# A graph-attention edge stage with visits of eight chunks instead of four, written out

## The chip, the cores and the metric

The kernel runs on one core of one Trainium2 chip. Times are device microseconds of that core, from the start of the program to its end. TensorE is called PE, VectorE DVE, ScalarE ACT, GpSimd POOL and SyncE SP, as the profile calls them.

## The reference

A graph layer and a mixture-of-experts layer over 6250 nodes with 256 features, each added to its input after a layer norm. In the graph layer there are 206250 edges, sorted by their destination, and four heads of 64 features:

```
z  = einsum('ni,hid->nhd', layernorm(x), W)          # 6250 x 4 x 64
es = einsum('nhd,hd->nh', z, a_src);  ed = einsum('nhd,hd->nh', z, a_dst)
e  = es[src] + ed[dst];  e = where(e >= 0, e, 0.01 * e)
ex = exp(e - segment_max(e, dst)[dst])
alpha = ex / segment_sum(ex, dst)[dst]
x  = x + segment_sum(alpha[:, :, None] * z[src], dst)
```

The second layer picks the best two of 16 experts for each node, runs each node's row through these two (256 to 512 with a relu, and back to 256), adds the results with softmax weights, and ends in a norm with gamma and beta.

## The kernel before

The program has five stages. Stage a makes z with the two attention terms behind it (a row of 260 numbers for each node, `z_table` in DRAM) and the index tables. Stage b, the **edge stage**, sums the messages. Stage c normalizes, computes the gates and sorts the rows by expert. Stage d runs the experts. Stage e adds each node's two expert rows, normalizes and writes the output.

In the edge stage 128 edges are a *chunk* and `G` = 4 chunks a *group*; there are 1612 chunks in 403 groups. The nodes are 49 tiles of 128. A *visit* is one group seen from one tile: since edges are sorted, a group belongs to one tile or, at a border, to two, so there are 402 + 49 = 451 visits. Tables in SBUF, made in stage a, tell for each visit its group, its ring place and its tile. They are read by register loads at run time.

What is done for a visit, and by whom:

- POOL (`gather`, L615 to 620) waits until the message that last used a ring place is done (`b_msg`), and then issues one indirect DMA for each chunk, which reads the 128 source rows. The ring has `RING` = 8 places of one group.
- SP (L571 to 600) relays what has landed to the other engines, and loads `dst_bc`, the destinations of a pair of groups spread over all partitions, once the pair's places are free (`replace_pair`, L576 to 581).
- DVE makes the matrix `ST` of destinations (`make_ST`, L674), PE multiplies it with the node terms (`destination`, L830), ACT copies the gathered terms out of the ring (`open_group`, L791).
- DVE adds both, applies the slope, the shift and the clamp (`e_add` L688, `e_lrelu` L693, `e_shift` L699, `e_clamp` L706), ACT takes the exponent (`exponent`, L798 and L800), and puts the position of each edge's node in the tile beside it (`locate`, L781).
- DVE makes the matrix `S` of positions (`one_hot`, L680) and multiplies rows by weights (`message`, L748); this is what frees the ring place, unless a further visit needs the group.
- PE sums over the edges of a chunk (`weigh`, L841: one matmul in two passes for each chunk), and DVE adds the sum to the tile's accumulator in SBUF (`accumulate`, L762).

Each engine's order is fixed by hand. `pipeline` (L56) writes a software pipeline: step i runs stage s for visit i - lag(s). It writes out the first 16 steps, then a loop with eight steps in its body (`eng.Fori`, L73), then the rest. `AHEAD` = 6 is how many visits the terms run ahead of the end, `MSG_TO_ACC` = 2 how many visits accumulate stands behind the message. DVE's order in one step is: look up, e_add, make_ST, e_lrelu, accumulate, e_shift, one_hot, e_clamp, message. PE's is: destination, weigh. Since waits in the loop depend on the loop's counter, they compare a semaphore with a register. The whole stage lies in one more loop, over passes, which is for inputs whose exponents spread too far; with these inputs it runs once. Semaphores go on counting from pass to pass (`k * VISITS + ...`).

In stage c DVE makes five small constants before it normalizes the first tiles (L1049 to 1054); one of them needs an iota of POOL's. In stage e the ring of loaded rows has 8 places, the diagonal matrices of weights 2, and the sums 4 banks.

Of the kernel before, what the change touches and what calls it, by code (L numbers as in the profile page):

```python
# [30 lines left out]
ALU = mybir.AluOpType  # L31
# [3 lines left out]
P = 128  # L35
G = 4
RING = 8
# [7 lines left out]
MSG_TO_ACC = 2  # L45
BATCH = 3
# [3 lines left out]
AHEAD = 6  # L50
# [4 lines left out]
def pipeline(eng, count, unroll, head, stages, tail=0, rounds=None):  # L55
# [38 lines left out]
def gnn_moe_kernel(nc, E, x, x_turned, src_cols, dst_cols, dst_flat, dst_last, W, a_src, a_dst, gate_w, gate_b, w1, b1, w2, b2, gamma, beta, out):  # L94
# [44 lines left out]
    with whole:  # L139
# [387 lines left out]
        b_dst = [sem(f"b_dst{i}") for i in range(PAIRED)]; b_rows = sem("b_rows"); b_begun = sem("b_begun")  # L527
# [7 lines left out]
        assert CLOSED >= 0 and CLOSED + 11 >= 2 * 8 + (VISITS - 2 * 8) // 8 * 8  # L535
        SH = 2 * HEADS
        SR = 8
        with ExitStack() as ctx:
# [8 lines left out]
            S = xs[:, KEPT:KEPT + 2 * SR, :].rearrange("p (s o) c -> p s (o c)", o=2).rearrange("p s (g e) -> p s g e", g=G)  # L547
            ST = xs[:, KEPT + 2 * SR:KEPT + 4 * SR, :].rearrange("p (s o) c -> p s (o c)", o=2)
# [13 lines left out]
            def _(sp):  # L562
                npass = sp.value_load(npass_i[0:1, 0:1], min_val=1, max_val=PASSES_MAX)
                with sp.Fori(0, npass) as k:
# [12 lines left out]
                    def replace_pair(g, at):  # L577

                        done = sp.value_load(group_free[0:1, bass.ds(g + 1, 1)], min_val=1, max_val=VISITS)
                        sp.wait_ge(b_ST, k * VISITS + done)  # L580
                        load_pair(g, at)

                    def relay_pair(at, r):
                        sp.wait_ge(b_dst[at], 16 * (k * len(range(at, PAIRS, PAIRED)) + r + 1))
                        sp.nop().then_inc(b_rows, 1)
                    sp.wait_ge(b_begun, k + 1)
# [5 lines left out]
                    rounds = GROUPS // RING - 1  # L592
                    with sp.Fori(0, rounds) as r:
                        for s in range(RING):
                            if s % 2 == 0:
                                relay_pair((s // 2 - 1) % PAIRED, r + (s > 0))
                            relay(r * RING + s, s, r)
                            if s % 2:
                                replace_pair((r + 1) * RING + s - 1, s // 2)
                    for g in range(rounds * RING, GROUPS):  # L600
# [6 lines left out]


            @block.gpsimd
            def _(pool):  # L610
                npass = pool.value_load(npass_i[0:1, 0:1], min_val=1, max_val=PASSES_MAX)
                with pool.Fori(0, npass) as k:
                    def gather(g, s, r):

                        done = pool.value_load(group_free[0:1, bass.ds(g, 1)], min_val=0, max_val=VISITS)  # L615
                        pool.wait_ge(b_msg, k * VISITS + done + 1)
# [5 lines left out]
                    for g in range(GROUPS):  # L622
                        gather(g, g % RING, g // RING)

            @block.vector
            def _(dve):
                step = stepper(dve, b_vstep)

                dve.sem_inc(b_msg, 1)
# [3 lines left out]
                with dve.Fori(0, npass) as k:  # L633
                    dve.sem_inc(b_begun, 1)

                    PASS_STEPS = 8
                    made = [0]

                    def pass_step(instruction):
                        made[0] += 1  # L640
                        instruction.then_inc(b_pstep, 1)
                        dve.wait_ge(b_pstep, k * PASS_STEPS + made[0])
# [18 lines left out]
                    dve.wait_ge(b_nodes, k + 1)  # L661
                    dve.sem_inc(apart, 1)
                    base = k * VISITS

                    def make_ST(v, s, r):
                        if early(v, SOON):
                            group = dve.value_load(visit_group[0:1, bass.ds(v, 1)], min_val=0, max_val=GROUPS - 1)
# [3 lines left out]
                        dve.wait_ge(b_rows, k * PAIRS + (group >> 1) + 1)  # L671
                        if not early(v, SR):
                            dve.wait_ge(b_dest, base + v - SR + 1)
                        nc.vector.tensor_scalar(ST[:, s, :], dst_bc[:, bass.ds(slot, 1), :].rearrange("p o f -> p (o f)"), iota_p[:, 0:1], None, ALU.is_equal).then_inc(b_ST, 1)  # L674

                    def one_hot(v, s, r):
                        dve.wait_ge(b_p, base + v + 1)
                        if not early(v, SR):
                            dve.wait_ge(b_sum, base + v - SR + 1)
# [3 lines left out]
                    def e_add(v, s, r):  # L683
                        dve.wait_ge(b_es, base + v + 1)
                        both = v + 2 - s % 2
                        dve.wait_ge(b_dest, base + (min(both, VISITS) if isinstance(v, int) else both))
# [4 lines left out]
                    def e_lrelu(v, s, r):  # L691
                        dve.wait_ge(b_estep, 3 * base + 3 * v + 1)
# [3 lines left out]
                    def e_shift(v, s, r):  # L696
                        dve.wait_ge(b_estep, 3 * base + 3 * v + 2)
# [5 lines left out]
                    def e_clamp(v, s, r):  # L703

                        dve.wait_ge(b_estep, 3 * base + 3 * v + 3)
                        nc.vector.tensor_scalar(earg[:, s % 4, 0, :], earg[:, s % 4, 2, :], 0.0, None, ALU.min).then_inc(b_arg, 1)  # L706

                    FIN_STEPS = 2 + BULK - 1
                    settled = [0]

                    def fin_step(instruction):
                        settled[0] += 1
                        instruction.then_inc(b_fstep, 1)
                        dve.wait_ge(b_fstep, k * FIN_STEPS + settled[0])
# [793 lines left out]
```

## Time and profile before

| | us |
|---|---|
| median of 3 runs (lowest, highest) | 3599.05 (3594.36, 3603.89) |
| profiled execution | 3600.38 |
| its span | 3598.6 |
| edge stage, POOL's first gather to its last | 80.5 to 2902.3 |
| edge stage, as a window behind the start | 143.0 to 2934.5 |
| stages c and d | 2934.5 to 3513 |
| stage e | 3513 to 3598.6 |

Over the span PE is busy 64%, DVE 48%, POOL 51%, ACT 21%; the mean granted clock of PE is 0.754 of full speed. The chain that ended last, which the page shows, holds only the last stages, and so tells nothing of the edge stage.

A row of the table of groups gives line, engine, operation, what is written and read, the number of instructions, then busy time and the mean of one in ns, then the idle time of the engine just before these instructions and what ended it. In a timeline the number in square brackets is the idle time before the instruction; the name behind the arrow is what released it, as the profile infers it.

### The profile page before, as it was taken

How to read it: one execution, taken by the hardware profiler on the slowest of the kernel's cores; microseconds unless marked ns; L12 is line 12 of the kernel's file. 1: busy time of each engine (PE TensorE's matmuls, PEld its weight loads, DVE VectorE, ACT ScalarE, POOL GpSimd, SP SyncE). 2: the span in 40 equal slices, each digit the busy share in tenths (PEclk: the TensorE clock that was granted, in tenths of full speed). 3: DMA queues.
4: the chain of work that ended last, by engine and by line, in shares of the span. 5: the costliest groups of instructions: out<-in, count | busy, mean ns of one | idle time of the engine just before them, and what ended most of it. 6: DMA issues, size and time to landing. Idle time of an engine off the chain costs nothing. (4 is left out here: it accounts for less than half of the span.)

```text
span 3598.6 us, 62960 instructions
## 1 busy us (share of the span) xinstructions
PE 2306.1 (64%) x10829; PEld 1975.8 (55%) x10830; DVE 1717.4 (48%) x4829; ACT 752.2 (21%) x2857; POOL 1839.3 (51%) x1949
## 2 busy tenths in 40 slices
PE   6456566666565665566656555656656655899996
PEld 4445455555454554555545544545555545699993
DVE  6354454444455444444444454544444567533335
ACT  4011111111111111111111111111111161455556
POOL 1655555555555555555555555555555510555546
PEclk8577767767767677777777777677676775899999
DMA  8333333333333333333333333333333321563336
GB/s 274 105 92 96 99 90 97 95 96 93 100 91 93 96 95 96 96 92 96 95 89 97 98 92 97 91 95 96 95 93 100 88 88 54 153 198 101 106 100 217
DMA packets 183312, 380.62 MB, mean 106 GB/s; under 512 B 38838, under 2 KB 86881, under 8 KB 182475
## 3 DMA queue, kind: packets, MB, share of 16 engines
q0 software_dynamic: 87744, 243.02, 24.8%
q1 hardware_dynamic: 79656, 122.51, 11.2%
q10 hardware_dynamic: 15842, 14.43, 1.7%
q14 instruction: 58, 0.47, 0.0%
q8 instruction: 12, 0.20, 0.0%
HBM read 345.87 MB, written 33.93 MB: 106 GB/s over the span
## 5 line engine op out<-in xcount | busy, mean ns | idle before, releaser
L620 POOL DMA_INDIRECT ring<-z_table,src_idx x1612 | 1545.6, 959 | 1282.5 <-DVE msg L748 852.5
L841 PE MATMUL psMb<-msg,xs 128*128 128x260 f32 x3608 | 1282.1, 517 | 974.5 <-DVE msg L748 972.3
L841 PEld LDWEIGHTS psMb<-msg,xs 128*128 128x128 f32 x3608 | 885.1, 258 | 1157.5 <-issue 968.5
L830 PEld LDWEIGHTS psEb<-nodes,xs 128*128 128x128 f32 x3608 | 592.0, 233 | 253.0 <-issue 205.8
L762 DVE TENSOR_TENSOR acc<-acc,psMb 128x260 f32 x451 | 191.8, 425 | 1031.5 <-DMA acc<-in_x_turned_dram 866.4
L830 PE MATMUL psEb<-nodes,xs 128*128 x3608 | 529.8, 273 | 187.9 <-issue 144.2
L748 DVE TENSOR_TENSOR msg<-ring,psPb 128x1024 f32<-128x1024 f32 x451 | 548.5, 1216 | 3.4 <-issue 3.3
L798 ACT ACTIVATE msg<-earg 128x16 f32<-128x16 f32 x451 | 97.3, 216 | 1513.1 <-DVE earg L706 1375.5
L674 DVE TENSOR_SCALAR xs<-dst_bc,iota_p 128x512 f32 x451 | 221.7, 492 | 306.1 <-issue 303.0
L680 DVE TENSOR_TENSOR xs<-iota_f,psPb 128x512 f32<-128x512 f32 x451 | 306.9, 680 | 1.8 <-issue 1.8
L781 ACT ACTIVATE psPb<-dst_col,visit_base 128x4 f32 x451 | 120.4, 267 | 553.7 <-issue 549.4
L1280 PE MATMUL psHd<-xT,w_sb 128*128 128x128 f32 x1728 | 212.3, 277 | 0.0
L1292 PE MATMUL psYd<-w_all,hid 128*128 x864 | 204.4, 380 | 3.7 <-ACT hid L1315 3.7
L1280 PEld LDWEIGHTS psHd<-xT,w_sb 128*128 128x128 f32 x1728 | 203.2, 193 | 0.1
L1248 POOL DMA_INDIRECT rows_sb<-norm_rows,src_sb x108 | 109.7, 1016 | 170.2 <-DVE src_sb L1325 153.7
L791 ACT COPY es_edge<-ring 128x16 f32 x451 | 91.8, 204 | 397.7 <-issue 358.6
L1336 DVE COPY xT<-psXd 128x256 f32<-128x256 f32 x108 | 45.9, 425 | 261.9 <-PE psXd L1270 242.1
L1292 PEld LDWEIGHTS psYd<-w_all,hid 128*128 128x128 f32 x864 | 156.2, 191 | 20.6 <-issue 4.1
L1303 ACT COPY w_sb<-w_all 128x1024 f32 x108 | 112.9, 1045 | 163.1 <-PE psHd L1280 103.9
L1255 POOL DMA_INDIRECT pair_rows<-y_sb,dst_sb x108 | 106.7, 988 | 45.6 <-issue 33.8
L1315 ACT ACTIVATE hid<-psHd,b1T 128x128 f32<-128x128 f32 x432 | 123.1, 368 | 29.9 <-issue 25.4
L693 DVE SCALAR_TENSOR_TENSOR earg<-earg 128x16 f32<-128x16 f32 x451 | 77.4, 172 | 67.8 <-issue 66.9
(210 smaller groups left out, 1417.5 us busy)
## 6 DMA issues: line engine op xcount, KB each, us to landing
dst_bc<-dst_rows SPq DMA_DIRECT2D x202, 256.0 KB
ring<-z_table,src_idx POOLq DMA_INDIRECT x1612
w_all<-in_L_ffn_w_dram SPq DMA_DIRECT2D x32, 512.0 KB
b_sb<-in_L_ffn_b_dram ACTq DMA_DIRECT2D x108, 128.0 KB
got<-pair_rows SPq DMA_DIRECT2D x48, 256.0 KB, 3.7
xs<-in_x_dram SPq DMA_DIRECT2D x5, 1536.0 KB, 10.7
z_table<-z_out SPq DMA_DIRECT2D x49, 130.0 KB, 7.0
norm_rows<-xnc SPq DMA_DIRECT2D x49, 128.0 KB, 1.7
```

The costliest lines, as they stand in the source:

```text
L620: nc.gpsimd.indirect_dma_start(ring[:, s, c, :], None, z_table, bass.IndirectOffsetOnAxis(ap=at, axis=0)).then_inc(b_landed[s], 16)
L674: nc.vector.tensor_scalar(ST[:, s, :], dst_bc[:, bass.ds(slot, 1), :].rearrange("p o f -> p (o f)"), iota_p[:, 0:1], None, ALU.is_equal).t ...
L680: nc.vector.tensor_tensor(S[:, s, :, :], over(iota_f[:, 0:P].unsqueeze(1), [P, G, P]), over(psP[s % 2][:, G * HEADS:G * HEADS + G].unsquee ...
L748: nc.vector.tensor_tensor(msg[:, s, :, 0:D].rearrange("p g (h d) -> p g h d", h=HEADS), ring[:, bass.ds(slot, 1), :, 0:D].rearrange("p o g ...
L762: nc.vector.tensor_tensor(at, at, psM[s % 2][:, 0:ROW], ALU.add).then_inc(b_acc, 1)
L781: nc.scalar.activation(psP[s % 2][:, G * HEADS:G * HEADS + G], dst_col[:, bass.ds(group * G, G)], ACT.Identity, bias=visit_base[:, bass.ds ...
L830: last = nc.tensor.matmul(dest_of(s)[:, c * SH:(c + 1) * SH], ST[:, s, c * P:(c + 1) * P], nodes[:, bass.ds(tile, 1), :].rearrange("p o c ...
L841: last = nc.tensor.matmul(psM[s % 2][:, 0:ROW], S[:, s, c, :], msg[:, s, c, :], start=c == 0, stop=c == G - 1)
L1280: last = nc.tensor.matmul(psH[s % 2][:, f * P:(f + 1) * P], w1_sb[:, s % 2, c, f * P:(f + 1) * P], xT[:, s % 2, c, :], start=c == 0, stop= ...
L1292: last = nc.tensor.matmul(psY[s % 2][:, 0:D], hid[:, s % 2, f, :], w2_f, start=f == 0, stop=f == FC - 1)
L1303: nc.scalar.copy(w1_sb[:, s % 2, :, :].rearrange("p c f -> p (c f)"), w_all[:, bass.ds(e, 1), 0:KD * F].rearrange("p o f -> p (o f)")).the ...
L1315: last = nc.scalar.activation(hid[:, s % 2, f, :], psH[s % 2][:, f * P:(f + 1) * P], ACT.Relu, bias=b1T[:, bass.ds(e, 1), f:f + 1].rearran ...
```

## The change

Groups have eight chunks, and there are half as many of everything that is counted in groups. `RING`, `AHEAD` and the rings of `S`, `ST` and `msg` are halved, so that they hold as many chunks as before. The accumulate stands one visit behind the message instead of two. There are 202 groups and 201 + 49 = 250 visits, and 1616 gathers. The bank of destinations that an even visit writes is one of two instead of four.

DVE, ACT, PE and SP write out all steps of the stage (`written_out`); waits are on constants. At the end of a pass SP waits until every semaphore stands at its last value, clears them, and lets the engines go on. ACT's `locate` uses the register that `open_group` has loaded. In stage c the constants are made in the pipeline's steps 4, 6 and 9; in stage e the rings are larger.

```diff
-G = 4
-RING = 8
+G = 8
+RING = 4
-MSG_TO_ACC = 2
+MSG_TO_ACC = 1
-AHEAD = 6
+AHEAD = 3
...
+def written_out(count, unroll, stages):
+    for i in range(count + max(lag for _, lag in stages)):
+        for stage, lag in stages:
+            v = i - lag
+            if 0 <= v < count:
+                stage(v, v % unroll, v // unroll)
...
-        SR = 8
+        SR = 4
...
-                        sp.wait_ge(b_ST, k * VISITS + done)
+                        sp.wait_ge(b_ST, done)
...
-                    rounds = GROUPS // RING - 1
-                    with sp.Fori(0, rounds) as r:
...
-                    for g in range(rounds * RING, GROUPS):
+                    for g in range(GROUPS):
...
+                    for done, total in ((b_group, GROUPS), (b_rows, PAIRS), (b_S, VISITS), ...):
+                        sp.wait_ge(done, total)
+                    sp.wait_ge(b_over, 4 * k + 4)
+                    for done in (*b_dst, b_group, b_rows, b_S, ...):
+                        sp.sem_clear(done)
+                    sp.sem_inc(b_go, 1)
...
-                        dve.wait_ge(b_sum, base + v + 1)
+                        dve.wait_ge(b_sum, v + 1)
...
-                    pipeline(dve, VISITS, SR, 2 * SR, [(settle, 11), (look_up, AHEAD + 1), (e_add, AHEAD), (make_ST, 0), (e_lrelu, AHEAD),
+                    written_out(VISITS, SR, [(settle, AHEAD + 2 + MSG_TO_ACC), (look_up, AHEAD + 1), (e_add, AHEAD), (make_ST, 0), (e_lrelu, AHEAD),
...
-                        group = act.value_load(visit_group[0:1, bass.ds(v, 1)], min_val=0, max_val=GROUPS - 1)
+                        group = held.pop(0)
...
-                            pe.wait_ge(b_arg, base + v - SR + 2)
+                            pe.wait_ge(b_arg, v - SR + 2)
...
-                    pipeline(pe, VISITS, SR, 2 * SR, [(destination, 0), (weigh, AHEAD + 1)])
+                    written_out(VISITS, SR, [(destination, 0), (weigh, AHEAD + 1)])
+                    pe.sem_inc(b_over, 1)
+                    pe.wait_ge(b_go, k + 1)
...
-                dve.wait_ge(c_iota, 2)
-                step(nc.vector.tensor_copy(reverse[:, :], reverse_i[:, :]))
-                step(nc.vector.tensor_copy(iota_h[:, :], iota_f[:, 0:P]))
-                step(nc.vector.tensor_scalar(tile_h[:, :], iota_f[:, 0:NT], 1.0, None, ALU.add))
-                step(nc.vector.memset(resets[:, :, :], 1.0))
-                step(nc.vector.memset(resets[:, :, 0:1], 0.0))
...
-        ER = 8
+        ER, DG = 16, 8
...
-            diag = sb(ctx, "diag", [P, 2, TOP, P])
-            psS = [ps(ctx, f"psSe{i}") for i in range(4)]
+            diag = sb(ctx, "diag", [P, DG, TOP, P])
+            psS = [ps(ctx, f"psSe{i}") for i in range(DG)]
...
-                pipeline(sp, NT, ER, ER, [(load, 0), (store, 7)])
+                pipeline(sp, NT, ER, ER, [(load, 0), (store, ER - 2)])
```

## Rows read from the trace of the kernel before

**Rows 1.** The page's first line: the span.
```profile
span 3598.6 us, 62960 instructions
```
**Rows 2.** Windows: us, busy us (instructions) of PE, PEld, DVE, ACT, POOL, PEclk, DMA share, GB/s.
```profile
143.00:2934.50 2791.50, 1681.47 (x7143) 1432.82 (x7142) 1342.08 (x3605) 371.18 (x1926) 1501.37 (x1575) 0.72 0.35 94
2934.50:2949.60 15.10, 0.00 (x0) 0.00 (x0) 2.45 (x8) 3.54 (x11) 0.66 (x4) 0.64 0.73 281
```
**Rows 3.** The page's table of groups.
```profile
L620 POOL DMA_INDIRECT ring<-z_table,src_idx x1612 | 1545.6, 959 | 1282.5 <-DVE msg L748 852.5
...
L762 DVE TENSOR_TENSOR acc<-acc,psMb 128x260 f32 x451 | 191.8, 425 | 1031.5 <-DMA acc<-in_x_turned_dram 866.4
...
L748 DVE TENSOR_TENSOR msg<-ring,psPb 128x1024 f32<-128x1024 f32 x451 | 548.5, 1216 | 3.4 <-issue 3.3
...
L680 DVE TENSOR_TENSOR xs<-iota_f,psPb 128x512 f32<-128x512 f32 x451 | 306.9, 680 | 1.8 <-issue 1.8
```
**Rows 4.** Waits of POOL: total us, times, longest us.
```profile
POOL ring L620 <- DVE msg L748: 852.5, 223, 9.1
POOL ring L620 <- issue: 429.9, 1389, 5.3
```
**Rows 5.** Timeline of POOL: start, us, line, [idle before <-releaser].
```profile
1999.00 0.94 POOL L620 DMA_INDIRECT ring<-z_table,src_idx  x1 [5.54 <-DVE msg L748]
...
2012.80 0.94 POOL L620 DMA_INDIRECT ring<-z_table,src_idx  x1 [0.30 <-issue]
2019.44 0.94 POOL L620 DMA_INDIRECT ring<-z_table,src_idx  x1 [5.70 <-DVE msg L748]
...
2028.30 0.95 POOL L620 DMA_INDIRECT ring<-z_table,src_idx  x1 [0.30 <-issue]
2034.41 1.03 POOL L620 DMA_INDIRECT ring<-z_table,src_idx  x1 [5.16 <-DVE msg L748]
```
**Rows 6.** Timeline of DVE in the same stretch.
```profile
2016.34 0.42 DVE L762 TENSOR_TENSOR acc<-acc,psMb 128x260 f32 x1 [9.90 <-DMA acc<-in_x_turned_dram]
2016.68 0.17 DVE L699 TENSOR_TENSOR earg<-earg,psEb 128x16 f32<-128x16 f32 x1
2016.77 0.68 DVE L680 TENSOR_TENSOR xs<-iota_f,psPb 128x512 f32<-128x512 f32 x1
2017.36 0.17 DVE L706 TENSOR_SCALAR earg<-earg 128x16 f32<-128x16 f32 x1
2017.44 1.22 DVE L748 TENSOR_TENSOR msg<-ring,psPb 128x1024 f32<-128x1024 f32 x1
...
2023.01 0.43 DVE L762 TENSOR_TENSOR acc<-acc,psMb 128x260 f32 x1 [0.74 <-PE psMb L841]
...
2031.31 0.42 DVE L762 TENSOR_TENSOR acc<-acc,psMb 128x260 f32 x1 [5.40 <-PE psMb L841]
```
**Rows 7.** Timeline of PE in the same stretch.
```profile
2007.93 2.00 PE L841 MATMUL psMb<-msg,xs 128*128 128x260 f32 x8
2009.77 0.95 PE L830 MATMUL psEb<-nodes,xs 128*128 x8
2018.88 3.83 PE L841 MATMUL psMb<-msg,xs 128*128 128x260 f32 x8 [8.15 <-DVE msg L748]
2022.50 1.71 PE L830 MATMUL psEb<-nodes,xs 128*128 x8
...
2024.07 3.68 PE L841 MATMUL psMb<-msg,xs 128*128 128x260 f32 x8
```
**Rows 8.** Sequencer instructions of L579 and L762: count, duration in ns, min/median/max.
```profile
L579 SPq FUSED_REGOPS  x394: 4/74/1383, 101.1 to 2857.6; - x197
L579 SPq SEQ_ASSERT  x198: 6/698/719, 102.4 to 2857.8; - x198
...
L762 DVEq ALU_OP  x898: 14/45/703, 142.9 to 2929.9; - x180
```
**Rows 9.** The same for the turns of DVE's loops, L73.
```profile
L73 DVEq COMPARE_BRANCH  x87: 5/56/85, 45.4 to 3585.1; - x87
```
**Rows 10.** DMA issues of the page: count, KB each.
```profile
dst_bc<-dst_rows SPq DMA_DIRECT2D x202, 256.0 KB
```
**Rows 11.** Timeline of DVE at the start of stage c.
```profile
2947.81 0.24 DVE L1050 CAST reverse<-reverse_i 128x16 f32<-128x16 int32 x1 [10.14 <-POOL valid L924]
...
2949.67 0.23 DVE L1048 RECIPROCAL rstd<-rstd 128x12 f32<-128x12 f32 x1
...
2968.64 0.96 DVE L1078 TENSOR_TENSOR xs<-xs,acc  x1 [4.15 <-ACT acc L968]
```
**Rows 12.** Windows in stage e, columns as in rows 2.
```profile
3540.00:3560.00 20.00, 15.08 (x56) 9.38 (x56) 13.21 (x56) 15.59 (x42) 14.78 (x29) 1.00 0.91 275
```

More of the change, by code:

```diff
@@ L526, in gnn_moe_kernel @@
         PAIRED, PAIRS = RING // 2, -(-GROUPS // 2)
-        b_dst = [sem(f"b_dst{i}") for i in range(PAIRED)]; b_rows = sem("b_rows"); b_begun = sem("b_begun")
+        b_dst = [sem(f"b_dst{i}") for i in range(PAIRED)]; b_rows = sem("b_rows"); b_over = sem("b_over"); b_go = sem("b_go")
         b_S = sem("b_S"); b_ST = sem("b_ST")
@@ L534, in gnn_moe_kernel @@
         CLOSED = VISITS - 1 - (NT - SETTLED)
-        assert CLOSED >= 0 and CLOSED + 11 >= 2 * 8 + (VISITS - 2 * 8) // 8 * 8
+        assert CLOSED >= 0
         SH = 2 * HEADS
-        SR = 8
+        PASS_STEPS = 8
+        FIN_STEPS = 2 + BULK - 1
+        SR = 4
+        SPAN = G * P // D
         with ExitStack() as ctx:
@@ L623, in _ @@
                         gather(g, g % RING, g // RING)
+                    pool.sem_inc(b_over, 1)
+                    pool.wait_ge(b_go, k + 1)
             @block.vector
@@ L1108, in keep_logit @@
                                             gate_row[:, :], ALU.add).then_inc(c_log, 1)
-                pipeline(dve, NT, PART, PART, [(add_sums, 0), (norm, 0), (next_part, 0), (keep_logit, 3)], tail=PART + 1)
+                pipeline(dve, NT, PART, PART, [(add_sums, 0), (norm, 0), (next_part, 0), (setup, 0), (keep_logit, 3)], tail=PART + 1)
                 dve.wait_ge(c_log, NT)
@@ L1375, in spread_shares @@
                 def spread_shares(t, s, r):
-                    if not early(t, 2):
-                        act.wait_ge(e_ps, t - 1)
-                    nc.scalar.activation(diag[:, s % 2, 0, :], ident[:, :], ACT.Copy, scale=share[:, 0, bass.ds(t, 1)]).then_inc(e_diag, 1)
+                    if not early(t, DG):
+                        act.wait_ge(e_ps, t - DG + 1)
+                    nc.scalar.activation(diag[:, s % DG, 0, :], ident[:, :], ACT.Copy, scale=share[:, 0, bass.ds(t, 1)]).then_inc(e_diag, 1)
                 def to_unit(t, s, r):
@@ L1385, in _ @@
                 act.wait_ge(d_done, 1)
-                pipeline(act, NT, ER, ER, [(spread_shares, 0), (root, 3), (to_unit, 4)])
+                pipeline(act, NT, ER, ER, [(spread_shares, 0), (root, DG - 3), (to_unit, DG - 2)])
             @block.tensor
@@ L1394, in combine @@
                     pe.wait_ge(e_got[s], 16 * (r + 1) + 16 * more)
-                    if not early(t, 4):
-                        pe.wait_ge(e_fin, 2 * (t - 4) + 2)
+                    if not early(t, DG):
+                        pe.wait_ge(e_fin, 2 * (t - DG) + 2)
                     for k in range(TOP):
-                        last = nc.tensor.matmul(psS[s % 4][:, 0:D], diag[:, s % 2, k, :], got[:, s, k, :], start=k == 0, stop=k == TOP - 1)
+                        last = nc.tensor.matmul(psS[s % DG][:, 0:D], diag[:, s % DG, k, :], got[:, s, k, :], start=k == 0, stop=k == TOP - 1)
                     last.then_inc(e_ps, 1)
@@ L1430, in spread_second @@
                 def spread_second(t, s, r):
-                    if not early(t, 2):
-                        pool.wait_ge(e_ps, t - 1)
-                    nc.gpsimd.tensor_tensor(diag[:, s % 2, 1, :], ident[:, :], over(share[:, 1, bass.ds(t, 1)], [P, P]), ALU.mult).then_inc(e_diag2, 1)
+                    if not early(t, DG):
+                        pool.wait_ge(e_ps, t - DG + 1)
+                    nc.gpsimd.tensor_tensor(diag[:, s % DG, 1, :], ident[:, :], over(share[:, 1, bass.ds(t, 1)], [P, P]), ALU.mult).then_inc(e_diag2, 1)
                 def finish(t, s, r):
@@ L1437, in finish @@
                     nc.gpsimd.tensor_tensor(y[:, s, :], y[:, s, :], xs[:, bass.ds(t, 1), :].rearrange("p o c -> p (o c)"), ALU.add).then_inc(e_y, 1)
-                pipeline(pool, NT, ER, ER, [(spread_second, 0), (finish, 4)])
+                pipeline(pool, NT, ER, ER, [(spread_second, 0), (finish, DG - 2)])
             pairs = pair_rows[0:TOP * NT * P, :].rearrange("(r k) c -> r k c", k=TOP)
```

134 lines of the change are left out of this document (74 added, 60 removed).

## The prediction

> **What bounds the kernel now.** I read the windows first. The stretch 143 to 2934.5 us, the edge stage, is 2791.5 us of a span of 3598.6, and in it no engine is busy for more than 61%: PE 1681 us, POOL 1501, DVE 1342 [rows 1, 2]. So the stage is bound by a chain, not by an engine's work. The table of groups says where it closes: L620, POOL's gathers, are busy 1545.6 us and idle 1282.5 us, and 852.5 us of that idle time waits for DVE's message, L748 [rows 3, 4]. The rest, 429.9 us, is POOL's own issue time. A gather therefore costs POOL (1545.6 + 429.9)/1612 = 1.2255 us, and POOL's stage is 1975.5 + 852.5 = 2828 us.
>
> The timelines show the form of the wait. POOL issues eight or twelve gathers in a row, then sits idle for 5.70 or 5.16 us, a mean of 5.43, until a message frees a place [rows 5]. 852.5/5.43 = 157 such cycles, so a cycle holds 451/157 = 2.9 visits. What happens in an idle time: the last gather's issue ends at 2013.74, DVE's accumulate starts 2.60 us later (2.06 us in the next cycle, 2029.25 to 2031.31), the message ends at 2018.66, 2.32 us after the accumulate's start, and POOL begins 0.78 us after that [rows 5, 6]. The odd part is the accumulate: it stood still for 9.90 us, though PE had run its last weigh by 2009.93 and had nothing left to do from 2010.72 on [rows 6, 7]. The releaser named in its row is a load of the first stage, long landed (866.4 of its 1031.5 us [rows 3]), so the profile does not know the true one. Both times DVE goes on just after POOL's burst has run out. In the same stretches the sequencers crawl: SP's assertion behind L579 takes 6 ns at best and 698 at the median, DVE's register operations at L762 45 ns at the median and up to 703 [rows 8]. I read this as: while gathers are in flight, engines get some way into the burst at full pace, and then what they finish is seen by others only when the burst ends. In the second cycle a sum is still prompt, 3.6 us after the burst's first gather (2019.44 to 2023.01); the next weigh ends at 2027.75, 8.3 us after it, and its accumulate comes at 2031.31, with the burst's end [rows 5 to 7]. So a cycle is one burst, and **the time is POOL's issue time plus the number of cycles times the idle time of one.**
>
> **The change part by part.**
> *Gathers.* 202 groups of eight make 1616 gathers instead of 1612: 1616 x 1.2255 = 1980 us, +5. The ring holds 32 chunks in either version and the look-ups run 24 chunks ahead in both, so a burst can be as long as now.
> *Visits.* 201 + 49 = 250 instead of 451, each with eight chunks. The two large operations of DVE double in width. One-hot takes 0.680 us for 512 elements and message 1.216 us for 1024 [rows 3], 0.536 us for each 512 more; one-hot becomes 1.22 us, message 2.29 us. Both stand between accumulate and the freed place, so that chain grows by 0.54 + 1.07 = 1.61 us to 3.93 us, and the idle time from 5.43 to 7.04 us.
> *Accumulate one visit behind the message instead of two.* Now DVE's step for visit v adds the sum of v-2, which PE finished during the step before. After the change message(v), weigh(v), accumulate(v), one-hot and message(v+1) are one chain: behind the waiting accumulate stand e_shift, one_hot, e_clamp and message of the next visit, and POOL waits for that message. One link is 0.22 us to weigh's start (2018.66 to 2018.88), the weigh, 0.30 us to the accumulate (2022.71 to 2023.01), 3.93 us. The weigh of four chunks takes 2.00 us at the high clock and 3.83 at the low one [rows 7], eight chunks twice that, 4.0 and 7.66 us. The granted clock is 0.72 in the stage, which is 44% of the time at 2.4 GHz [rows 2]: 6.05 us in the mean. So a link is 8.45 (high), 10.5 (mean) or 12.1 us (low clock). After an idle time the first message stands at 3.93 us after the accumulate, POOL begins at 4.7 and is through that group's eight gathers at 14.5; the next message ends at 14.4 and could start POOL at 15.2 in the mean, 13.2 or 16.8 at the two clocks. That leaves POOL a hole of 0 to 2.3 us, 0.7 in the mean.
> *Two banks for destinations instead of four.* An even visit's destination waits for the e_clamp of three visits before instead of seven; the weigh is queued behind it. The clamp is 2.3 us ahead of the message's end, and the matmuls of a destination double from 0.95 to 1.85 us (high) or 1.71 to 3.4 us (low) [rows 7]. At the high clock it fits, at the low one the weigh is 1.1 us late every other visit: 0 to 0.6 us a visit, I take 0.3. With the hole: 0 to 2.9 us a cycle, I take 1.0. Idle time of a cycle: 7.04 + 1.0 = 8.04 us.
> *Written out, constants, one register look-up less.* These take register work from DVE, ACT and PE. Between accumulate and message DVE's five instructions follow without a hole (2.32 us [rows 6]), so on the path there is nothing to take: 0. It could be worth more if the pace in a burst hangs on the number of instructions; that is a rival below.
> The loop turns go. A branch takes DVE 56 ns at the median and 85 at most, 87 times over the whole kernel [rows 9]: under 8 us in all, 0 on the path. The Trainium skill, Runtime: NRT & Kernel Launch, section Instruction fetch mechanics, says that a taken branch out of the fetched window stalls the engine, and prefers unrolled code. By that rule the change would gain at each of DVE's turns; the rows show no such stall at any of them, so the sum goes without it.
> *SP's row loads.* Half as many, 512 instead of 256 KB [rows 10], with two pairs of places. A pair is asked for after its last group's look-up and needed about three visits later, over 24 us; one transfer of 512 KB at the 94 GB/s that the whole stage moves now [rows 2] lasts 5.6 us. Hidden: 0; without cover it would be 5.6 us for each of 101 loads, less what other rows overlap.
> *End of the stage.* SP now waits for some 25 semaphores and clears as many before the engines go on: 50 instructions at the 74 ns of its register operations, +4 us (up to 35 at 0.7 us each) [rows 8].
> *Next stage.* DVE's constants move behind the norm; DVE now waits 10.14 us for POOL's iota there and needs 1.9 us for the constants, but the x tiles are being reloaded meanwhile at 281 GB/s, and 18 us later DVE waits 4.15 us for ACT [rows 2, 11]: -4 us (0 to -12).
> *Last stage.* More banks and deeper rings. Its middle 40 us run at 0.91 DMA share [rows 12]; only the entry can gain: -5 us (+3 to -12).
>
> **The sum.** How many visits n a cycle holds decides. The first message (visit m) comes in the idle time, m+1 9.7 us after the burst's first gather in the mean, m+2 only if the weigh of m+1 is seen inside the burst. Now a weigh issued that late isn't [rows 5 to 7]: n = 2, which is 16 chunks a cycle against 2.9 x 4 = 11.6 now. 125 cycles x 8.04 = 1005 us, with POOL's 1980 it is 2985 against 2828, +157. With +4, -4, -5: +152 on the profiled execution's 3600.4 us (it stands 1.3 above the median of the runs): **3750 us, slower**. Its own range, holes of 0 to 2.9 us: 1980 + 880 to 1980 + 1243, or 3630 to 3990. The break-even is n = 250 x 8.04/(2828 - 1980) = 2.37 visits.
>
> **Rivals.**
> *Three visits a cycle.* A burst of sixteen or more gathers lasts 20 us instead of 10 to 15, so the second weigh may still be seen in time, and POOL then runs on. For it: 2.9 visits fit now. Against: those have accumulate a whole visit behind. 83 x 8.04 = 670, 2650, -178 and -5: **3415 us**.
> *The hold goes (the other side).* If it depends on how many instructions an engine executes in a burst, 250 visits with constants have well under half of DVE's and ACT's instructions; PE's matmuls stay. It decides once the sum of a visit is seen within a link everywhere. Then the chain of links bounds: 250 x 10.5 = 2625, -203 and -5: **3390 us**; at the high clock 2112, 2880 us, at the low one 3025, 3790 us. For it: in the rows DVE runs 15 or so instructions inside a burst, then stops. Against: PE, with the same number of matmuls, would still be held. The Trainium skill, NOTIFIC — the notification-queue block, section 7.1, says that a full pipeline of event records can hold its producers; that would give the count of instructions a reason. No row here shows such records.
> *One visit a cycle.* If the hold goes by time alone, from about 5 us after the first gather, the sum of m at 5.8 us is already late; the rows have only 3.6 us as prompt and 8.3 as late. Then 250 x 7.04 = 1760, 3740, +912: **4505 us**; if so in half of the cycles, 1.5 visits, 167 x 8.04, +495: 4090 us.
> *The change cancels out*, n near 2.37: 3600 us.
>
> **Chances.** Two visits 0.43, three 0.22, no hold 0.15 (a clock that leaves it slower aside), one or one and a half 0.12, near break-even 0.06 as same and 0.02 as a small gain. Faster 0.39, same (within 0.3%, about what a measurement tells) 0.06, slower 0.55. The range goes from 3230, under the three visits and the middle of the lost hold, to 4080, one and a half visits.
>
> **What would show it.** POOL's waits for L748 should be about 125 of 7 to 8 us, some 1000 us together, in bursts of 16 gathers; message 2.29 us; one accumulate in two held for 10 us or more, one prompt. Fewer than 105 idle times, or accumulates that are prompt throughout, prove the forecast wrong, and sequencer instructions that no longer take 0.7 us say that the hold went.

## The result and the profile after

| | before | after |
|---|---|---|
| median | 3599.48 us (10 runs) | 3928.44 us (9 runs) |
| ratio, with 95% interval | | 1.091 (1.0891 to 1.0929) |
| profiled span | 3598.6 | 3921.6 |
| edge stage, first to last accumulate | 2792 | 3119 |
| end of the last accumulate to stage c's first instruction | 2.1 | 9.0 |
| stage c, its first instruction to ACT's table load for the softmax of the gates | 80.2 | 79.7 |
| stage e, first norm statistics to the end | 80.2 | 64.0 |

Slower, as forecast, but by 329 us instead of 151. From the start of the span to the end of the last accumulate the profiled execution loses 332 us; the pass end costs 7 more, stage e gives 16 back.

The page of the changed kernel, the rows that answer to [rows 1, 3]:

```profile
span 3921.6 us, 46495 instructions
...
L636 POOL DMA_INDIRECT ring<-z_table,src_idx x1616 | 1547.7, 958 | 1608.7 <-DVE msg L761 1076.1
...
L775 DVE TENSOR_TENSOR acc<-acc,psMb 128x260 f32 x250 | 106.4, 426 | 1913.7 <-remote 953.6
L761 DVE TENSOR_TENSOR msg<-ring,psPb 128x2048 f32<-128x2048 f32 x250 | 570.6, 2282 | 0.0
...
L694 DVE TENSOR_TENSOR xs<-iota_f,psPb 128x1024 f32<-128x1024 f32 x250 | 303.6, 1215 | 0.0
```

POOL's waits, as [rows 4], and the window of the stage, as [rows 2]:

```profile
POOL ring L636 <- DVE msg L761: 1076.1, 122, 19.6
POOL ring L636 <- issue: 527.3, 1493, 18.1
```

```profile
143.00:3258.00 3115.00, 1966.13 (x7894) 1646.52 (x7894) 1202.90 (x2008) 227.97 (x1133) 1498.79 (x1576) 0.71 0.30 84
```

The sizes of single operations came as worked out (message 2.28 us, one-hot 1.22), and so did the number of POOL's waits for the message (122 where about 125 were forecast). The longest wait is 19.6 us, where the kernel before had 9.1. A stretch of the changed kernel shows why. First POOL, as [rows 5]:

```profile
2002.09 0.94 POOL L636 DMA_INDIRECT ring<-z_table,src_idx  x1 [12.42 <-DVE msg L761]
...
2020.99 0.95 POOL L636 DMA_INDIRECT ring<-z_table,src_idx  x1 [0.30 <-issue]
2029.63 0.94 POOL L636 DMA_INDIRECT ring<-z_table,src_idx  x1 [7.70 <-DVE msg L761]
...
2042.08 0.94 POOL L636 DMA_INDIRECT ring<-z_table,src_idx  x1 [2.76 <-DVE msg L761]
...
2050.82 0.95 POOL L636 DMA_INDIRECT ring<-z_table,src_idx  x1 [0.30 <-issue]
2063.89 0.94 POOL L636 DMA_INDIRECT ring<-z_table,src_idx  x1 [12.12 <-DVE msg L761]
```

Then DVE, its accumulates and messages, as [rows 6]:

```profile
2007.12 0.43 DVE L775 TENSOR_TENSOR acc<-acc,psMb 128x260 f32 x1 [4.95 <-PE psMb L858]
...
2008.77 2.28 DVE L761 TENSOR_TENSOR msg<-ring,psPb 128x2048 f32<-128x2048 f32 x1
...
2024.91 0.43 DVE L775 TENSOR_TENSOR acc<-acc,psMb 128x260 f32 x1 [12.99 <-remote]
...
2026.56 2.28 DVE L761 TENSOR_TENSOR msg<-ring,psPb 128x2048 f32<-128x2048 f32 x1
...
2049.71 2.27 DVE L761 TENSOR_TENSOR msg<-ring,psPb 128x2048 f32<-128x2048 f32 x1
...
2059.16 0.43 DVE L775 TENSOR_TENSOR acc<-acc,psMb 128x260 f32 x1 [6.32 <-PE psMb L858]
...
2060.82 2.28 DVE L761 TENSOR_TENSOR msg<-ring,psPb 128x2048 f32<-128x2048 f32 x1
```

And PE, as [rows 7]:

```profile
2011.11 6.10 PE L858 MATMUL psMb<-msg,xs 128*128 128x260 f32 x16 [2.61 <-issue]
2026.93 3.58 PE L847 MATMUL psEb<-nodes,xs 128*128 x16 [9.73 <-DVE earg L720]
2030.36 6.69 PE L858 MATMUL psMb<-msg,xs 128*128 128x260 f32 x16
...
2053.47 5.39 PE L858 MATMUL psMb<-msg,xs 128*128 128x260 f32 x16
```

The weigh that starts at 2011.11 ends at 2017.21, in the middle of the burst; its accumulate comes at 2024.91, 2.97 us after the burst's last issue ended (2020.99 + 0.95). That is the hold of the forecast. The message ends at 2028.84, POOL starts at 2029.63: an idle time of 7.70 us where 7.04 was worked out. The last idle time is another kind. The message of 2049.71 ends at 2051.98, inside it, and POOL does not start: that visit's group is needed by a further tile, so it frees no place. POOL waits for one more link, a weigh, an accumulate and a message, and starts after 12.12 us.

Counted over the whole timeline, POOL has 158 idle times over 0.5 us behind a gather. 26 have no message in them (34 us together), 91 have one (481 us), and **41 have two (644 us, 15.7 us each)**. In all 41 the first message is of a visit that frees no place; in none of the 91 is it. The kernel before has 12 idle times with two messages, of 8.7 us each.

### The profile page after: what moved, and what is told of

It is laid out like the page before. It is cut to its first block and busy times, and to the rows that moved or that the text cites. A ratio compares the mean times of both kernels' runs of the same rounds, so it can differ in the third digit from the quotient of the medians.

```text
span 3921.6 us, 46495 instructions
## 1 busy us (share of the span) xinstructions
PE 2598.9 (66%) x11613; PEld 2197.5 (56%) x11614; DVE 1575.6 (40%) x3220; ACT 600.2 (15%) x2053; POOL 1840.1 (47%) x1953
## 5 line engine op out<-in xcount | busy, mean ns | idle before, releaser
L858 PE MATMUL psMb<-msg,xs 128*128 128x260 f32 x4000 | 1428.8, 534 | 615.8 <-DVE msg L761 514.5
L858 PEld LDWEIGHTS psMb<-msg,xs 128*128 128x128 f32 x4000 | 1081.0, 277 | 896.7 <-DVE msg L761 537.7
L847 PE MATMUL psEb<-nodes,xs 128*128 x4000 | 596.2, 282 | 583.1 <-DVE earg L720 286.4
L775 DVE TENSOR_TENSOR acc<-acc,psMb 128x260 f32 x250 | 106.4, 426 | 1913.7 <-remote 953.6
L761 DVE TENSOR_TENSOR msg<-ring,psPb 128x2048 f32<-128x2048 f32 x250 | 570.6, 2282 | 0.0
L814 ACT ACTIVATE msg<-earg 128x32 f32<-128x32 f32 x250 | 57.3, 229 | 2332.8 <-DVE earg L720 1543.6
L694 DVE TENSOR_TENSOR xs<-iota_f,psPb 128x1024 f32<-128x1024 f32 x250 | 303.6, 1215 | 0.0
L688 DVE TENSOR_SCALAR xs<-dst_bc,iota_p 128x1024 f32 x250 | 188.8, 755 | 7.0 <-issue 7.0
L807 ACT COPY es_edge<-ring 128x32 f32 x250 | 54.3, 217 | 354.6 <-issue 334.0
L796 ACT ACTIVATE psPb<-dst_col,visit_base 128x8 f32 x250 | 67.5, 270 | 227.1 <-DVE msg L761 197.7
## 6 DMA issues: line engine op xcount, KB each, us to landing
xs<-in_x_dram SPq DMA_DIRECT2D x5, 1536.0 KB, 10.5
```

Source lines behind the costliest of these rows:

```text
L694: nc.vector.tensor_tensor(S[:, s, :, :], over(iota_f[:, 0:P].unsqueeze(1), [P, G, P]), over(psP[s % 2][:, G * HEADS:G * HEADS + G].unsquee ...
L761: nc.vector.tensor_tensor(msg[:, s, :, 0:D].rearrange("p g (h d) -> p g h d", h=HEADS), ring[:, bass.ds(slot, 1), :, 0:D].rearrange("p o g ...
L847: last = nc.tensor.matmul(dest_of(s)[:, c * SH:(c + 1) * SH], ST[:, s, c * P:(c + 1) * P], nodes[:, bass.ds(tile, 1), :].rearrange("p o c ...
L858: last = nc.tensor.matmul(psM[s % 2][:, 0:ROW], S[:, s, c, :], msg[:, s, c, :], start=c == 0, stop=c == G - 1)
```

## The experiments

Runs made together share a chip, and the groups of runs differ by 1%: the kernel before gave 3600 to 3602 us in some and 3634 to 3640 in others, and chip 9 gave both. So comparisons across groups go by the ratio to the kernel before. A sum is called late below when its accumulate starts over 1.5 us after both the weigh's end and the accumulate before; the first 10 and the last 16 visits are left out of the count. With the accumulate one visit behind the message, a late sum is a held one. With two visits it can also be late because it waits for its turn in DVE's order, so there the count says little.

**One visit more of slack.**

```diff
-MSG_TO_ACC = 1
+MSG_TO_ACC = 2
```

> The changed kernel, but with the accumulate two visits behind the message again (MSG_TO_ACC = 2), in visits of eight chunks. Theory C (the serial chain): in the changed kernel a visit whose sum is seen at once takes 10.5 us from accumulate to accumulate, and 76 of 224 visits wait a further 6.5 us for a sum that is held until the burst of gathers ends. With a step of slack both mostly disappear from POOL's path: two messages follow one another after a hold, bursts get to three groups, some 83 cycles of 7 to 8 us: edge stage 3319 - 143 us shorter by 400 to 550, total about 3450 (3370 to 3570). Theory W (the wider visits are what costs: the operations of DVE twice as long, 250 visits of eight chunks instead of 225 worth): no change of the chain helps much, 3850 to 3930.

Measured: 3489.38 us, ratio 0.9705 (0.968 to 0.973). The single constant is worth 439 us (434 by the ratios): with it the changed kernel is faster than the kernel before. Idle times with two messages fall from 41 to 6, POOL's waits for L761 from 1076 to 676 us. Theory C holds, W falls: wide visits cost nothing where the chain has slack.

**Four banks.**

```diff
+        DB = 8
...
-            psE = [ps(ctx, f"psEb{i}") for i in range(SR // 2)]
+            psE = [ps(ctx, f"psEb{i}") for i in range(DB // 2)]
...
-                        dest = dest_of(s).rearrange("p (g c) -> p g c", g=G)
+                        dest = dest_of(v % DB).rearrange("p (g c) -> p g c", g=G)
...
-                        if s % 2 == 0 and not early(v, SR):
-                            pe.wait_ge(b_arg, v - SR + 2)
+                        if s % 2 == 0 and not early(v, DB):
+                            pe.wait_ge(b_arg, v - DB + 2)
```

> The changed kernel with four banks for the destinations instead of two, so that an even visit's destination waits for the clamp of seven visits before instead of three. In the changed kernel even visits start their weigh 0.76 us later than odd ones and 46 of them against 30 of the odd ones are held. Theory B (the wait for the bank does it): -0.76 x 125 = -95 us, and up to 16 holds of 6.1 us less, -100: 3740 to 3835. Rival (the delay is given back elsewhere, since the hold ends with POOL's burst in any case): 3900 to 3940.

Measured: 3949.08 us, ratio 1.0959 (1.0941 to 1.0977), no gain. Message to weigh fell from 0.43 to 0.05 us and a prompt link from 10.52 to 9.97, as expected, but late sums rose from 76 to 85 of 224 and waited 7.7 instead of 6.8 us. What a link gains is given back in the hold; the kernel is even 0.5% slower. With this and MSG_TO_ACC = 2 together it is the same:

> Visits of eight chunks, accumulate two visits behind, and four banks for destinations. With the chain slack, PE's weighs stand 5 us behind their message in the mean, and the clamp that an even destination waits for is late then. Theory B2 (the wait for the bank holds PE back now that the chain does not): 3489 - 30 to - 120, 3370 to 3460. Rival (given back in the hold, as with one visit, where four banks shortened a link from 10.5 to 10.0 us and gained nothing): 3475 to 3505.

Measured: 3542.86 us, ratio 0.9707 (0.9665 to 0.9749) against 0.9705.

**No gathers in flight.** POOL issues only the first four groups; all else runs on their rows.

```diff
-                        for c in range(G):
+                        for c in range(G) if g < RING else ():
...
-                        sp.wait_ge(b_landed[s], 16 * G * (k * uses(s) + r + 1))
+                        if g < RING:
+                            sp.wait_ge(b_landed[s], 16 * G * (k + 1))
```

> The changed kernel without its gathers behind the first four groups: POOL still waits for its messages, and every look-up, matmul and sum is made, on the rows of the first four groups. Theory H (the hold comes from gathers in flight): no sum is held any more, every visit is a link of 10.2 to 10.5 us: edge stage 250 x 10.4 = 2600 instead of 3150, total 3380 (3300 to 3430). Rival (the sums come late for another reason): 3850 or more. Rival (POOL's issue or the landing of rows sets the pace): the stage falls far under 2500, since nothing is left to wait for, total under 3200.

Measured: 3327.78 us, ratio 0.9241 (0.9222 to 0.9259). No sum of 224 is late, every visit is one link, 10.24 us in the mean, and 250 x 10.24 = 2560 us is the stage. The page of that kernel names one releaser for all of the accumulate's idle time:

```profile
L776 DVE TENSOR_TENSOR acc<-acc,psMb 128x260 f32 x250 | 106.2, 425 | 1349.1 <-PE psMb L859 1349.1
```

So late sums come with gathers, and the links alone bound the changed kernel's edge stage at some 2560 us.

**Writing out alone.**

```diff
-G = 8
-RING = 4
+G = 4
+RING = 8
...
-MSG_TO_ACC = 1
+MSG_TO_ACC = 2
...
-AHEAD = 3
+AHEAD = 6
...
-        SR = 4
+        SR = 8
```

> The changed kernel with groups of four chunks again (rings, look-ups and accumulate as before): what is left of the change is the written-out stage with waits on constants, and the edits to the last two stages. Theory 0 (writing out is worth nothing on the path): the edge stage as before, 2854 us, the pass end +7, stage e -16: 3590 (3570 to 3605). Rival (the hold depends on how many instructions an engine runs, and the register work is gone): at least 60 us less, under 3540. Rival (long straight code is fetched late while gathers run): over 3620.

Measured: 3490.96 us, ratio 0.9701 (0.9685 to 0.9717): 110 us less, of which the last stage is 15 and the edge stage's last accumulate 106 earlier. Theory 0 falls. Sequencer instructions for a visit fell from 20.6 to 15.0 on DVE and from 14.5 to 9.0 on ACT, POOL's idle times over 3 us from 143 to 132. Two runs were to put these instructions back, empty:

> The written-out kernel with four chunks (3491 us), with 6 empty sequencer instructions a visit put back on DVE, 5 on ACT and 4 on PE, which is what the loop version had more. Theory N (the hold depends on how many instructions an engine runs in a burst, and that is why writing out gained 106 us in the edge stage): most of it goes again, 3550 to 3600. Rival L (it was the loop turns, or the longer register work on the path): 3485 to 3510.

> The same with three times as many: 18, 15 and 12 a visit. Theory N: in proportion, 100 us for each six on DVE and what goes with them: 3700 to 3850. Rival L: 3490 to 3530; their own time is under 0.9 us a visit on DVE, which waits there anyway.

Measured: 3591.98 and 3595.96 us, ratios 0.9859 (0.9843 to 0.9876) and 0.9869 (0.9849 to 0.9888). The built programs hold no empty instructions, so these are the written-out kernel twice more: on that chip it gains 1.3 to 1.4%, and has 143 idle times. They tell nothing of N and L, and they show that this kernel's gain differs from one group of runs to the next. What goes with it is the time from POOL's last issue to the first accumulate in POOL's idle times over 3 us: 2.53 us at the median in the kernel before, 1.96 in g4_out, 2.68 in g4_nops, which runs the same instructions as g4_out. So the number of instructions does not settle it. Real loads were tried instead, with the base beside them:

```diff
+LOADS = 3
...
+                        for _ in range(LOADS):
+                            dve.value_load(visit_word[0:1, v:v + 1], min_val=0, max_val=...)
                         word[0] = dve.value_load(visit_word[0:1, v:v + 1], ...)
```

> Written out, four chunks, with three more register loads a visit on DVE, which come to 9 more sequencer instructions there (the empty instructions of the earlier try were not in the built program: those two runs were the written-out kernel again, on another chip). Theory N (the hold depends on how many instructions an engine runs in a burst): 50 to 110 us more than the run without them beside it. Rival L (it was the loop turns, or the register work on the path): 0 to 25 us more.

> The written-out kernel with four chunks once more, on the same chip as the three others, as their base. It gave 3491 where the kernel before gave 3602, and 3592 and 3596 (in the two runs with the empty instructions) where that gave 3640; 0.970 to 0.988 of the kernel before is expected.

Measured: 3737.6 us with the loads, 1.0389 (1.0373 to 1.0405); 3481.37 without, 0.9668 (0.9631 to 0.9706). 256 us for nine instructions a visit is far more than either theory gave. From POOL's last issue to the accumulate the median rose from 1.95 to 3.31 us: DVE itself is held in the loads (single steps of them take 0.70 us in a burst) and runs what is left of them (0.30 + 0.19 + 0.02 us each) after the release, with POOL waiting. So added loads do reach the path, at the release; whether the count of instructions also brings the hold on earlier stays open.

**The serial chain with four chunks.**

```diff
-MSG_TO_ACC = 2
+MSG_TO_ACC = 1
```

> Written out, groups of four chunks, but accumulate one visit behind the message: the serial chain without the wide visits. Against the same kernel with two visits (3491 us). Theory C (the chain costs by itself): a prompt link is 2.32 + 0.2 + 2.85 + 0.32 = 5.7 us for four chunks, and a cycle lets one message through in POOL's idle time and one more in the burst; 451 visits at 6.9 to 7.5 us in the mean, edge stage 3100 to 3400: total 3750 to 4050. Theory W (the chain costs only with visits of eight chunks, since a visit that frees no place then puts a whole link of 10.5 us into POOL's idle time): 3491 to 3560.

Measured: 3658.85 us, ratio 1.0049 (1.0032 to 1.0065); the same written-out kernel with two visits gave 3592 and 3596 on that chip, so the chain costs 65 us there, near W's upper end and far from C. A slower clock is part of it: PE's granted clock is 0.59 between 200 and 2900 us, where g4_nops has 0.72 between 200 and 2800, and a weigh takes 3.61 us instead of the 2.85 expected. Only 10 of 425 sums are late. A link is 6.3 us and a group's gathers 4.9, so POOL stands still for 1 to 2 us before most groups, and the hold does not set in. This gave the next idea.

**Breaks between bursts.** POOL writes a spare tile four times behind each group, each write waiting for the one before. Nothing else changes but the spare tile, its semaphore `b_spare`, and SP's wait for it and its clearing at the end of the pass. The new lines stand in `gather`, behind the group's gathers; `g % 1 == 1 - 1` holds for every group.

```diff
+                        if g % 1 == 1 - 1:
+                            for i in range(4):
+                                if made[0]:
+                                    pool.wait_ge(b_spare, made[0])
+                                nc.gpsimd.memset(spare[:, :], 0.0).then_inc(b_spare, 1)
+                                made[0] += 1
```

> The changed kernel, with POOL writing a spare tile four times behind each group of eight gathers: an idle time of about 1.3 us for the DMA queues between groups, and nothing else. Theory H (sums are held as long as gathers follow one another without a break, and a break of a little over a microsecond lets them out; in the run with a serial chain of four chunks such breaks stood before most visits, and only 10 of 425 sums were late): POOL issues 10% slower and the kernel gets faster. The 76 late sums go, links are 10.5 us, edge stage 250 x 10.5 to 11.4 = 2630 to 2850 instead of 3123: 3440 to 3660 on a chip that gives the changed kernel 3928. Rival P (POOL's own time is the bound, a pause only adds): 3930 to 4190.

Measured: **3336.99 us**, ratio 0.927 (0.9257 to 0.9283), 591 us less than the changed kernel, by making its busiest queue wait, and less than Theory H expected. 1 sum of 224 is late, and visits are 10.24 us apart in the mean, which is the link without gathers. POOL's waits in that kernel:

```profile
POOL ring L639 <- issue: 635.6, 1571, 1.8
...
POOL ring L639 <- DVE msg L771: 133.8, 44, 5.4
```

SP's assertion, which [rows 8] had at a median of 0.70 us, is slow only where gathers run without breaks: in the changed kernel 45 of 99 took over 100 ns, up to 1327, and with breaks all take 18. DVE's register work is no such sign: none of its 3709 sequencer instructions in the changed kernel's edge stage takes over 0.33 us, though 76 sums are held. For SP, first the changed kernel, then the one with breaks:

```profile
L591 SPq SEQ_ASSERT  x99: 3/18/1327, 112.6 to 3171.5; - x99
```

```profile
L593 SPq SEQ_ASSERT  x99: 18/18/18, 113.3 to 2595.0; - x99
```

The same behind each group of four chunks, with slack:

> Written out, four chunks, accumulate two visits behind, with the same pause behind each group of four. Theory H: 273 of 425 sums were late without it; with it none, POOL is the bound with 403 x (4.9 + 1.3) = 2500 us, edge stage 2500 to 2620 instead of 2686: 3300 to 3420 where the kernel without the pause gives 3490. Rival P (a pause only adds): 3500 to 4000.

Measured: 3559.23 us, ratio 0.9887 (0.9873 to 0.9901), slower than without breaks beside it (0.9668), as P had it. But not for P's reason: POOL waits 51 us for messages in all instead of 719, and has no idle time over 3 us. The break is 2.16 us, not 1.3, and 403 of them are more than the hold cost. The count of late sums did not go to none as expected: it is 394 of 425, since with two visits a sum waits for its turn. Sums for which DVE itself stood idle, over 1.5 us behind both the weigh's end and DVE's operation before, are the held ones here: 142 of 425 without breaks, none with them. Half as many breaks:

```diff
-                        if g % 1 == 1 - 1:
+                        if g % 2 == 2 - 1:
                             for i in range(4):
```

> Written out, four chunks, the long pause behind every second group, so behind eight chunks. Behind every group it took all waits for messages away, and POOL's own time was the bound (420 breaks of 2.16 us, 3559). Theory H: the same with half the breaks, POOL 2355 us, 3230 to 3320. Rival (bursts of eight chunks are long enough for holds with the smaller visits): 3400 to 3560.

Measured: 3200.12 us, ratio **0.8806** (0.8793 to 0.8818); POOL has 219 idle times over 0.5 us, 201 of them the breaks, and none over 3 us. That is a little under Theory H's range. POOL is the bound: 1982 us of issue and 470 us of idle time.

Breaks behind each group of eight, with MSG_TO_ACC = 2:

> Eight chunks, accumulate two visits behind, and the pause (2.16 us from one group's last gather to the next's first, as measured) behind each group. With the serial chain the same pause gave 3337, with every visit a link of 10.24 us. Theory H+C (the pause takes the hold, and the serial chain is what is left): POOL becomes the bound, 202 x (9.8 + 1.86) = 2355 us, edge stage 2430 to 2530 instead of 2550: 3230 to 3320. Rival (with the hold gone the chain costs nothing, since PE and DVE need their 10 us for eight chunks anyway): 3325 to 3350.

Measured: 3222.02 us, ratio 0.8868 (0.8851 to 0.8885), a little under the range of H+C. Against g8_pause at 0.927 this is the chain's price without a hold: 0.040, some 145 us. With the hold it was 439.

The kernel before, with breaks behind every second group:

> The kernel before, with its loops, and the same pause behind every second group. Theory H (what limited it was the hold, and the number of instructions matters only inside it): 3250 to 3350 with the loops left as they are. Rival N (the loops' instructions cost by themselves): 3400 to 3590.

Measured: 3367.1 us, ratio 0.9267 (0.9254 to 0.928): between the two theories. The kernel before gains 267 us by breaks alone, but 40 idle times over 3 us are left (202 us), which the written-out kernel with the same breaks does not have.

One write (range(1)) instead of four, in the kernel of eight chunks with MSG_TO_ACC = 2:

> The same with one write instead of four, a break of about 1.2 us. If that is enough to let the sums out: POOL 202 x 10.8 = 2180, 3080 to 3200. If it is too short: sums are late again, 3330 to 3490.

Measured: 3538.14 us, ratio 0.9722 (0.9692 to 0.9752), as with no break at all: one write left only 0.39 us between the gathers, not 1.2. Two and three writes, in the written-out kernel with four chunks and breaks behind every second group:

> The same with two writes, a break of about 0.98 us. If it is enough: POOL 2105 us, 0.81 to 0.83 of the kernel before. If it is too short, as 0.39 us was: 0.95 to 0.99, with some 130 waits for messages of 5 us.

> The best version so far (written out, four chunks, accumulate two behind, a break of 2.16 us behind every second group), with three writes of the spare tile instead of four. One write made a break of 0.39 us, four 2.16: three should make 1.57. If that still lets all sums out (theory H with a threshold below): POOL 201 x (9.8 + 1.27) = 2225 us, 120 less: 0.847 of the kernel before (0.84 to 0.86). If not, waits for messages come back and it gets no better than 0.88.

Measured: 3316.78 us, 0.9214 (0.9191 to 0.9237), and **3166.32 us, 0.8797** (0.8782 to 0.8811). Neither lies where it was expected. The breaks were 1.65 and 1.9 us: longer than worked out, since 1.17 us pass behind the last write. At 1.65 us 49 idle times over 3 us are left, at 1.9 none; POOL's waits for messages with two writes, then with three:

```profile
POOL ring L639 <- DVE msg L771: 268.3, 110, 7.5
```

```profile
POOL ring L639 <- DVE msg L771: 37.8, 100, 2.2
```

So a break of 0.39 us does nothing for POOL's waits (tried with eight chunks only), 1.65 us takes part of them and 1.9 us all that are over 3 us. Held sums, as counted for g4_pause, are not gone there: they are 162 of 425 with breaks of 1.9 us and 63 with 2.16, but with two visits of slack POOL no longer waits long for them. Three writes (0.8797) and four (0.8806) are the same within their intervals, both 12% under the kernel before.

## Why the prediction was right and where it was wrong

- *A cycle is a burst with a hold at its end.* Right, and shown: with no gathers, or in the changed kernel with breaks between them, the sums are prompt. In the changed kernel, with packets less than 1 us apart taken as one burst, all of the 53 sums whose weigh ended 10 us or more after a burst's first packet were late, and 17 of the 122 whose weigh ended in its first 6 us. The bursts of 16 gathers came too: 74 of the 93 between idle times over 3 us.
- *The link.* 3.94 us from accumulate to message, 5.71 for the weigh, 10.52 in all where the sum is prompt; 3.93, 6.05 and 10.5 were worked out. The weigh's 0.3 us less and the bank's 0.2 us more nearly cancel, so the total is a little better than its parts.
- *The sum.* Here it failed: "125 cycles x 8.04 = 1005 us". POOL's own time was right (1992 against 1980), the idle time was 1159. The step counted the visits that free no place as visits like others, two to a cycle. Where the message of one is the first in an idle time, POOL waits a whole link more: 41 idle times of 15.7 us, 644 us, against 8.04 each. The 91 with one message were shorter than worked out (5.3 us), so two errors partly cancel. The same by visits: "n = 2" would be every second sum held, and only 76 of 224 were, but POOL's queue did not run on in between. The 148 prompt visits took a link of 10.5 us each and the 76 late ones 16.7, in the mean 12.6 us, where the forecast comes to 2985/250 = 11.9. The rows could have told it: 451 visits and 403 groups are 48 such visits, and the accumulate one visit behind leaves nothing beside which their link could run. 41 of the 48 did so. Slack takes these idle times away (mta2: 6 are left).
- *Two banks.* The size was right (0.43 us from message to weigh instead of 0.2), the price was not: four banks gave nothing, since late sums then waited longer.
- *Written out: 0 on the path.* Wrong for four chunks: the written-out kernel is 110 and 118 us faster in two groups of runs and 44 to 48 in a third, some 15 of them in the last stage. No run has eight chunks with the loops. The term was read off the stretch between accumulate and message; the gain lies in front of the accumulate, at the release (2.53 us before, 1.96 and 1.95 in the groups with the large gain, 2.68 in the other). What shortens it is not shown. The Trainium skill, Runtime: NRT & Kernel Launch, section Instruction fetch mechanics, prefers unrolled code because a taken branch to a target outside the fetched pages stalls the engine. The sign of the gain agrees; that stall itself no run here shows.
- *Rivals.* That the hold goes with fewer instructions did not happen in the changed kernel, where 76 of 224 sums are late. The sign named for it (sequencer instructions that no longer take 0.7 us) did come, at DVE and at SP's median, and misled: the holds stayed. One visit a cycle did not come either.
- *Pass end +4, stage c -4, stage e -5.* Measured +7, -0.5 and -16. In stage c PE waits for the weights of the gates now, and DVE for PE:

```profile
3275.49 0.21 DVE L1057 TENSOR_SCALAR rden<-acc 128x52 f32<-128x52 f32 x1 [9.04 <-PEq L550]
...
3289.34 1.11 PE L1008 MATMUL psTc<-ident,xnc 128*128 128x128 f32 x4 [23.46 <-DMA gate<-in_L_ffn_gate_w_dram]
...
3291.55 0.17 DVE L1134 TENSOR_TENSOR logits<-psLc,gate_row 128x16 f32<-128x16 f32 x1 [8.64 <-PE psLc L1016]
```

So the +329 is, along this path of runs beside which the kernel before gave 3599 to 3602 us: writing out with four chunks -110 (the last stage's 15 in it), eight chunks with slack nothing more (3489 against 3491), and the accumulate one visit behind +439. With breaks the same constant costs some 145; the rest is its meeting with the hold.

What the hold is, no run shows. That a break of the gathers ends it, and that it begins some microseconds into a burst, is shown; whether instructions or time bring it on is not. Nor is it shown whether it comes from POOL's issuing or from the transfers in flight, since every run that stops one stops the other. Every run has a span and a granted clock beside its time, so records were taken in each; whether the hold is there without them is open as well.

## What to carry to other kernels

When an engine waits and the profile names a releaser that was done long ago, look at what else is in flight: here a queue that never paused held the others back, and making it pause behind every eight gathers was worth 591 us, more than any change of the schedule. Before taking slack from a chain, count the steps that feed nobody (here visits that free no place): 41 of 48 of them then put a whole link into the wait. An edit that shortens a link can gain nothing while a hold sets the end (four banks); whether it gains once the hold is gone was not run.

## What the hardware showed unexpectedly

Making the busiest queue pause made the whole faster: with 201 breaks of 1.9 us the stage's gathers took 2415 us from the first issue to the last, instead of 2722 without them. And the same program gained 3.0 to 3.3% in two groups of runs and 1.3 to 1.4% in a third, with 132 to 135 idle times over 3 us in the two and 143 in the third. The cause is not shown. The chip alone need not be it: the kernel before gave 3600 and 3634 us on chip 9.
